# Attention masks: from products on TensorE to additions on VectorE in PSUM, in part of the groups and tiles

### Which function is being tuned?

```python
# block 1: 8 heads, each pixel attends to its 5x5 neighbourhood
scores = jnp.einsum('ngdhw,ngdhwk->nghwk', qh, kh)
scores = jnp.where(m_win[None, None], scores, -jnp.inf)     # pixels outside the image
att = jax.nn.softmax(scores, axis=-1)
out = jnp.einsum('nghwk,ngdhwk->ngdhw', att, vh)
...
# block 3: causal token attention, N = 1024, 8 heads of 128
attn = jnp.einsum('bhqc,bhkc->bhqk', q, k) * SCALE
attn = jnp.where(causal_mask, -jnp.inf, attn)
attn = jax.nn.softmax(attn, axis=-1)
out = jnp.einsum('bhqk,bhkc->bhqc', attn, v)
```

### What was edited?

From group 8 on TensorE no longer writes the mask; each of the 32 small products writes its region afresh (start and stop both set), and VectorE adds the float32 mask to the whole bank, in place, before it takes the maxima. In the second half of token attention (tiles 32 to 63) the product with the causal mask is left out, and VectorE adds the 128x128 mask in place ahead of the maximum. Groups 0 to 7 and tiles 0 to 31 stay as they were.

```diff
+        MASKS_ON_PE = 8
...
-                    pe.matmul(ps[:, n % 2, :], identb[:], wmask[:, (i > 0) + (i == NB - 1), :], start=True, stop=False)
+                    on_pe = n < MASKS_ON_PE
+                    if on_pe:
+                        pe.matmul(ps[:, n % 2, :], identb[:], wmask[:, (i > 0) + (i == NB - 1), :], start=True, stop=False)
                     for s, j in enumerate(ORDER):
                         for half in (slice(0, P // 2), slice(P // 2, P)):
                             mm = pe.matmul(ps[half, n % 2, s * KB:(s + 1) * KB].rearrange("p (x y) -> p x y", y=WIN),
                                            qm[half, n % 2, j, :, :].rearrange("p h q -> p (h q)"),
                                            k0[half, b % 2, BS * j:BS * j + WIN, BS * i:BS * i + WIN],
-                                           start=False, stop=(s == NB - 1))
+                                           start=not on_pe, stop=(s == NB - 1 or not on_pe))
...
-                        in_parts(pe, dst, qh[:, p, qs], ql[:, p, qs], xh[:, c:c + w], xl[:, c:c + w], stop=not last)
-                        if last:
+                        mm = in_parts(pe, dst, qh[:, p, qs], ql[:, p, qs], xh[:, c:c + w], xl[:, c:c + w], stop=not last or hf == 1)
+                        if last and hf == 0:
                             mm = pe.matmul(dst[:, w - P:w], identr[:], cmask[:], start=False, stop=True)
                     mm.then_inc(sc_mm, 1)
...
                 def below_max(n):
                     wait(dve, s0_ready, n + 1)
                     wait(dve, pt_mm, n - 3)
+                    i = n % NB
+                    if n == MASKS_ON_PE:
+                        dve.wait_ge(d_const, 16 * (len(W_CONST) + 1))
+                        dve.wait_ge(d_mask, 16)
+                    if n >= MASKS_ON_PE:
+                        link(dve.tensor_tensor(ps[:, n % 2, :], ps[:, n % 2, :], wmaskf[:, (i > 0) + (i == NB - 1), :], ALU.add))
                     s = ps[:, n % 2, :].rearrange("p (j k) -> p j k", k=KB)
...
             def stage3(k):
                 wait_loaded(dve, 2)
+                dve.wait_ge(masks_ready, 1)
...
                 def maxima(s):
                     wait(dve, sc_mm, s + 1)
+                    hf, g, t = tile_of(s)
+                    if hf == 1:
+                        w = (t + 1) * P // 2
+                        own = ps[:, 2 * (s % 2) + 1, w - P:w]
+                        link(dve.tensor_tensor(own, own, cmask[:].bitcast(F32), ALU.add))
                     dve.tensor_reduce(nmax2[:, s % 8:s % 8 + 1], scored(s), AX.XY, ALU.max, negate=True).then_inc(mx_done, 1)
```

### What did one profiled run look like?

The page is one execution under the profiler, slowest core; times in us unless marked ns, Lnnn a source line. Parts: engine busy times, 40 slices in busy tenths (PEclk is TensorE's granted clock), DMA queues, the critical chain, the costliest instruction groups (busy, mean ns, idle before and its releaser), DMA issues.

```text
span 552.9 us, 11633 instructions; the slowest of 8 cores (546.4 to 552.9 us)
## 1 busy us (share of the span) xinstructions
PE 526.2 (95%) x4486; PEld 405.7 (73%) x4486; DVE 373.4 (68%) x701; ACT 343.7 (62%) x681; POOL 215.4 (39%) x234
## 2 busy tenths in 40 slices
PE   6989999999999988999999999999999899999897
PEld 5777877787755556788899888997755598566585
DVE  1596657656665556777787666674477689749985
ACT  1575766566556666677776666666376576339785
POOL 3254544445323654233333222224220329107933
PEclk8899999999999999999999999999999999999999
DMA  7941222222200000000000000020260000001200
GB/s 213 277 130 56 73 64 60 59 65 79 64 1 6 5 2 0 1 1 2 1 0 3 1 1 1 0 79 1 66 262 0 1 1 1 2 1 68 84 2 19
DMA packets 12430, 24.23 MB, mean 44 GB/s; under 512 B 4320, under 2 KB 5944, under 8 KB 11992
## 3 DMA queue, kind: packets, MB, share of 16 engines
q1 hardware_dynamic: 12376, 23.49, 13.8%
HBM read 22.95 MB, written 0.28 MB: 42 GB/s over the span
## 4 chain that ended last, share of the span: by engine, by line
PE 74%; DVE 11%; ACT 4%; issue 3%; PEldq 3%; POOL 1%; DMA 1%; PEld 1%; SPq 0%; POOLq 0%; DVEq 0%; ACTq 0%
PE ps L316 11%; PE ps L317 10%; PE ps L318 10%; PE ps L1015 6%; PE ps L714 5%; PE ps L691 5%; DVE moe_hl L312 4%; PE ps L726 3%; PE ps L702 3%; PEldq L441 3%; DMA wv<-in_wv 1%; POOL prob L2309 1%; PE ps L671 1%; PE ps L829 1%; PE ps L688 1%
## 5 line engine op out<-in xcount | busy, mean ns | idle before, releaser
L2373 POOL TENSOR_SCALAR prob<-prob,rsum 128x128 f32<-128x128 f32 (+3 forms) x64 | 47.9, 748 | 117.4 <-DVE rsum L1612 117.4
L312 DVE TENSOR_TENSOR pTl<-ps,pTh 128x512 fp32r<-128x512 f32 (+2 forms) x96 | 50.2, 551 | 46.2 <-ACT pTh L2123 45.9
L1953 ACT ACTIVATE uT<-ps,gshift,grstd 128x1024 f32<-128x1024 f32 (+1 forms) x32 | 36.8, 1151 | 43.5 <-PE ps L714 43.3
L2291 POOL TENSOR_TENSOR prob<-prob,sum 128x512 f32<-128x512 f32 x32 | 34.3, 1072 | 69.1 <-DVE sum L1453 62.8
L2123 ACT ACTIVATE pTh<-ps 128x512 fp32r<-128x512 f32 (+2 forms) x96 | 43.7, 490 | 24.7 <-PE ps L1015 24.2
L2114 ACT ACTIVATE prob<-ps,nmax 128x128 f32<-128x128 f32 (+3 forms) x64 | 47.6, 744 | 8.3 <-DVE nmax L1606 8.2
L312 DVE TENSOR_TENSOR moe_hl<-moe_h,moe_hh 128x512 fp32r<-128x512 f32 x48 | 47.8, 1021 | 7.3 <-ACT moe_hh L2195 5.5
L1435 DVE TENSOR_REDUCE max<-ps 128x8 f32<-128x512 f32 x32 | 22.0, 688 | 39.4 <-PE ps L691 39.4
L1606 DVE TENSOR_REDUCE nmax<-ps 128x1 f32<-128x128 f32 (+3 forms) x64 | 47.8, 748 | 0.2 <-PE ps L1005 0.2
L1015 PE MATMUL ps<-ident,prob 128*128 128x128 f32 x288 | 43.2, 277 | 0.9 <-POOL prob L2373 0.8
L1015 PEld LDWEIGHTS ps<-ident,prob 128*128 128x128 f32 x288 | 33.1, 140 | 10.2 <-POOL prob L2373 6.4
(11 more groups left out here) (355 smaller groups left out, 1382.5 us busy)
## 6 DMA issues: line engine op xcount, KB each, us to landing
xwin<-in_xwin SPq DMA_DIRECT2D x32, 256.0 KB, 2.7
moe_w<-in_moe_w SPq DMA_DIRECT2D x2, 2048.0 KB, 11.3
X<-in_x SPq DMA_DIRECT2D x4, 512.0 KB, 8.2
moe_cb<-rows SPq DMA_DIRECT2D x4, 512.0 KB, 5.3
wqkvT<-in_wqkv SPq DMA_DIRECT2D x1, 1536.0 KB, 11.9
moe_w<-in_moe_w SPq DMA_DIRECT2D x2, 512.0 KB
taps<-in_taps SPq DMA_DIRECT2D x1, 928.0 KB
wmaskf<-in_wmask SPq DMA_DIRECT2D x1, 512.0 KB
```

What stands on the lines that cost most here:

```text
L312: return eng.tensor_tensor(dst, whole, high.bitcast(F32), ALU.subtract)
L1953: act.activation(dst.rearrange("p h s q -> p s h q"), src.rearrange("p u (m h q) -> p (u m) h q", h=H0, q=QB), ACT.Identity, bias=gshift[: ...
L2373: pool.tensor_scalar(pr, pr, rsum2[:, s % 4:s % 4 + 1], 1.0, ALU.mult, ALU.mult).then_inc(nm_done, 1)
```

### How long did it take before?

| | us |
|---|---|
| median of 3 runs (549.38 to 550.67) | 549.87 |
| the profiled execution's own time | 554.72 |
| span of its slowest core (the other seven: 546.4 to 547.6) | 552.9 |
| TensorE busy | 526.2 (95%) |
| VectorE busy | 373.4 (68%) |
| ScalarE busy | 343.7 (62%) |
| GpSimd busy | 215.4 (39%) |

### Faster or slower?

Change in run time: -1.1%.

| | before | after |
|---|---|---|
| median, us | 550.27 (549.38 to 551.99, 4 runs) | 544.63 (543.60 to 545.58, 4 runs) |
| span of core 3 in the profiled execution, us | 547.0 | 541.8 |
| VectorE busy, us (slowest core) | 373.4 | 397.7 |
| TensorE busy, us (slowest core) | 526.2 | 515.5 |

The ratio is 0.9893, with a 95% interval of 0.9862 to 0.9925: 5.6 us faster by the medians. The forecast was 543.8 us, 6.1 us faster.

What follows compares the result with a forecast made beforehand. The prediction took TensorE to bound both the first stage and token attention. From 549.9 us it took 6.9 us for removed mask products and added 0.8 us given back, for 543.8 us, range 541.5 to 547.5.

Steps and rivals of the forecast that it cites:

- 24 mask products of the first stage: First stage, groups 8 to 31: each mask product removed from TensorE's chain of waits saves 0.21 us, 5.0 us in all.
- 32 mask products of token attention: Token attention, tiles 32 to 63: each mask product removed from TensorE's chain saves 0.06 us, 1.9 us in all.
- Given back: Brief waits in crowded groups of the first stage and the final tile's longer tail cost 0.8 us together.
- mostly fits: First stage: VectorE's group with the addition takes 3.2 us, 3.8 with a pad, against 3.36 us of TensorE.
- a tail at the end of token attention: Final tile of token attention: its longer tail shares the 0.8 us given back with brief waits in crowded groups.
- the exponentials and their bank: Token attention: 32 additions of about 0.3 us delay exponentials, but their bank is asked for nearly two tiles later.
- The way to a slower time: First stage: added 0.7 us enters the probabilities loop, 24 groups wait some 0.5 us each; 555 us, chance of slower 0.06.

### Why the prediction came out right in the sum, and wrong in two of its terms

The time went from 550.3 to 544.6 us, 5.6 us less, where 6.1 were forecast. The main cause is the one forecast: in the kernel before TensorE was the only engine on the chain of waits (core 3, from 50 to 150 us and from 274 to 372 us), and the mask products stood on it. With the products removed and no mask added at all the kernel took 541.4 us against 549.6, on core 3 8.4 us less in the two places. What is left to explain is how 8.4 us became 5.5 on core 3.

| term | forecast | measured on core 3 | by |
|---|---|---|---|
| 24 mask products of the first stage | -5.0 | -5.16 | no masks added |
| 32 mask products of token attention | -1.9 | -3.25 | no masks added |
| given back in the first stage | (+0.8 in all) | +2.43 | 134.02 - 131.59 us |
| given back in token attention | | +0.51 | 222.81 - 222.30 us |
| sum | -6.1 | -5.47 | |

**The products of the first stage: right.** The forecast took 0.21 us for each from the chain of waits; nearly every undisturbed group became 0.21 to 0.22 us shorter.

**The products of token attention: too small by 1.3 us.** The forecast took 0.06 us, the line of the mask product alone. The float32 product of 128 columns also delays the one behind it: in the kernel before, the first product of 512 columns behind a mask took 0.28 us in the chain, after the change 0.24. From tile to tile the distance to the kernel before grows by 0.10 to 0.11 us. That is what a product of 128 columns takes in a row of its kind. The chain after the change (core 3) shows it, where three products of 128 columns follow three of 256:

```profile
350.05 0.12 PE ps L317
350.17 0.12 PE ps L318
350.29 0.06 PE ps L316
350.35 0.11 PE ps L317
350.46 0.11 PE ps L318
```

The first two lines are products of 256 columns, the last three of 128. The first of the three reads 0.06 and the next two 0.11 us: the chain books the rest on the line that follows. The reason may be the weight load that each product has: it may not hide behind a product that is shorter than itself. The Trainium skill, "TensorE: Matmul & The Clock Gate", section on LDWEIGHTS, gives columns / 1.2 ns for a load, by which 107 ns is an estimate for 128 columns. The places of 0.11 us agree with it, while the load's own record here reads 0.19 us; no run here changed the load alone, so this stays an argument.

**Given back: too small by 2.1 us.** The forecast held VectorE's round (3.2 us, or 3.8 with a pad) against TensorE's (3.36 us) and said that most padded rounds are longer on TensorE too. The two numbers were right: 3.77 us was measured for a padded round. Four of the six padded rounds were indeed longer on TensorE. The step that failed is that VectorE "mostly fits", with the 0.8 us put for the rest: 2.9 us were given back, 2.4 of them in the first stage. Three places hold nearly all of the 2.9 us (groups 18, 27 and 29 lost 0.1 us more each; why is not shown). Round n is the stretch from the scores of group n to those of group n + 1:

- Rounds 10 and 17 have a pad on VectorE and nothing extra on TensorE. VectorE runs 0.4 us over there, starts the next round late, and TensorE's first product behind the scores (the values product) waits 0.66 and 0.58 us for it. With groups 10 and 17 masked by TensorE again both waits were gone and the first stage took 0.95 us less, although it had two products more; so the shortage is local, and less than one addition. A different order on VectorE, the pad behind the addition of the head outputs, moved most of the wait from group 12 to group 13 and gained 0.35 us in the stage. At group 19 the wait stayed, but there the new order also made a pad of 1024 columns longer (1.59 us instead of 0.77), so for that group the order alone was not tested.
- At the end of the first stage VectorE also scales half of the sums (uT), which TensorE waits for. The addition of the last group stands ahead of that: from the last scores to this scaling 4.31 us passed instead of 3.57, TensorE waited 0.63 us, and the way to the second stage became 0.73 us longer. It was the same 0.73 us in each kernel with all or nearly all additions of the first stage, also in the one that kept every product. The forecast had placed a tail at the end of token attention, which lost nothing.
- Around tiles 34 to 39 VectorE has, besides its tiles, the remainders of a value piece and of two query pieces and the head sums. The chain of core 3, TensorE alone at these tiles in the kernel before, now leaves TensorE for 5.2 us and passes over VectorE with its addition (L1620) and the reciprocal behind it (L1627) to GpSimd's normalisation (L2388), for which the transposes (L1018) wait:

```profile
277.84 1.02 DVE pTl L312 x2
278.86 0.60 DVE vl L312
279.46 0.22 DVE ps L1620
279.73 0.71 issue
280.44 0.16 DVE rsum L1627
280.69 1.15 POOL prob L2388
281.88 1.09 PE ps L1018 x8
```

  VectorE was busy 14.7 of 16 us there, and 63.9 of 80 us in the rest. Rows of the view by stretches, slowest core (length; PE, PEld, DVE, ACT and POOL busy):

```profile
272.00:288.00 16.00, 15.93 (x98) 13.93 (x98) 14.67 (x31) 12.24 (x25) 5.27 (x6) 1.00 0.01 2
288.00:368.00 80.00, 80.00 (x481) 71.37 (x480) 63.88 (x134) 50.40 (x108) 24.28 (x26) 1.00 0.04 14
```

On core 3 the lead over the kernel before was 2.9 us at the start and still at the end of six tiles (36 to 41, from 277 to 296 us); behind them it grew by 0.10 us with each. Against the kernel without additions 0.06, 0.27 and 0.13 us were lost there in three steps, nearly all of the 0.51 us. The largest is the wait of the transposes at 281.88 us in the chain above; the other two were not traced to a wait. The forecast had looked at the exponentials and their bank here, and not at the transposes.

The granted clock was 1.00 in both stretches, so nothing of this is a matter of TensorE's clock.

**The way to a slower time did not occur.** It would have needed a wait of 0.5 us in each of 24 groups; two had one, at groups 12 and 19, and both waited for the addition of the head outputs and not for probabilities. Even with every product kept and all additions on top the kernel was only 2.2 us slower (551.8 against 549.6 us), for 26 us of work more on VectorE (24 x 0.70 + 32 x 0.29).

That the gain came out within 0.6 us of the forecast owes something to luck: one term was 1.3 us too small and one 2.1 us too small, with opposite signs.

### What carries over to other kernels?

To price a short product on the chain of waits, take the line behind it too: compare that line with the same product elsewhere in the chain, since a product of 128 columns read 0.06 us and was worth 0.10. When work moves to an engine that is busy 68% on average, compare the two engines round by round, padding, piece work and the end of the stage included; here most rounds took the additions for nothing, and 2.9 of 8.4 us were given back, nearly all at three places. Leaving the work where it was in just two rounds gained 0.95 us of TensorE's stretch, where another order on the full engine gained 0.35 us and lengthened one of its instructions.

### What did the runs show of the hardware?

The cost of a product does not end at its own line. In the changed kernel's chain of waits on core 3, where products of one size follow each other and each has a weight of its own, a product of 128 columns takes 0.11 us, one of 256 columns 0.12 us and one of 512 columns 0.23 us. So a product of 128 columns cost nearly as much as one of 256, and one of 256 half as much as one of 512.

The time of a VectorE instruction can depend on when GpSimd starts its own. The pad of 1024 columns took 0.77 us on core 3 where it started 0.16 us ahead of GpSimd's normalisation, which then took 1.50 us instead of 1.04. Where it started 0.05 us behind the normalisation, it took 1.59 us and the normalisation 1.04. Cores 0, 5 and 6 agree (0.76 to 0.77 us in the one order, 1.58 to 1.60 in the other). The pads of 448 columns, started as closely behind, took 0.73 to 0.75 us instead of 0.69. That the two engines stand in each other's way is inferred from these times; no run moved GpSimd's instruction alone.
